# An attention stage: row maxima in tiles of 64 queries, and an output projection as three products

## The diff under test

The scores for the maxima are laid out in half tiles of 64 queries: each half of the PSUM partitions is filled by its own products, so that a late row has 192 keys in place of 256 and the mask tile is 64 wide. VectorE puts the parts' maxima together (join_max) and splits them into two bf16 parts before they are transposed, so that the transposition is three bf16 products with the identity and one copy of 16 rows follows, where two operations on 8 rows stood. The output projection becomes three fp32r products for each one in f32, of high and low parts of the sums and the weights; VectorE makes the product's high part, GpSimd makes the product again and subtracts the high part from it.

```diff
--- before.py
+++ after.py
@@ -21,6 +21,7 @@
 AX = mybir.AxisListType.X
 
 P = 128
+HP = P // 2
 B, S, E = 16, 256, 256
 H, D = 16, 16
 NX, FF, NAV = 8, 512, 128
...
@@ -70,7 +72,8 @@
         hN = sb("hN", [P, B * TT, E])
         ident = sb("ident", [P, P])
         identb = sb("identb", [P, P], BF16)
-        maskb = sb("maskb", [P, P], BF16)
+        maskb = sb("maskb", [P, HP], BF16)
+        upper = sb("upper", [P, 2])
         half = sb("half", [P, 2])
         stat = sb("stat", [P, 2, TT, 6])
         mv = sb("mv", [P, 2, TT, 2])
...
@@ -83,7 +86,7 @@
         idx8 = sb("idx8", [B // 2, 2, 8], U32)
         idxr = sb("idxr", [1, B], U32)
 
-        mB = sb("mB", [HU, 2, 2, S], BF16)
+        mB = sb("mB", [2 * HU, 2, S], BF16)
 
 
         early = ExitStack()
...
@@ -104,7 +107,8 @@
         w1H = sb("w1H", [P, CH, 3, E], F32R)
         w1L = sb("w1L", [P, CH, 3, E], F32R)
 
-        wp_sb = sb("wp_sb", [P, UPI, E])
+        wpH = sb("wpH", [P, UPI, E], F32R)
+        wpL = sb("wpL", [P, UPI, E], F32R)
         bqk_sb = sb("bqk_sb", [P, UPI, 2])
         bv_col = sb("bv_col", [P, UPI])
         bp_sb = sb("bp_sb", [P, E])
...
@@ -117,8 +121,13 @@
         OS = sb("OS", [P, 2, 2, S])
         AU = sb("AU", [P, 2, S])
         SC = sb("SC", [P, 2, S])
-        AC = sb("AC", [P, RING, S])
-        mx = sb("mx", [P, 2, TT * HU])
+        ACH = sb("ACH", [P, RING, S], F32R)
+        ACL = sb("ACL", [P, RING, S], F32R)
+        wp_sb = OS[:, 0:UPI, 1, :]
+        mx = sb("mx", [P, 2, TT, HU])
+        mxp = sb("mxp", [P, 2, TT, 2, HU], BF16)
+        mxe = sb("mxe", [P, 2, HU, 2])
+        mxl = sb("mxl", [P, 2, HU])
 
 
         cur[0] = 0
...
@@ -430,8 +443,11 @@
             for m in (ident, identb):
                 pool.affine_select(out=m[:, :], in_=m[:, :], compare_op=ALU.not_equal, fill=1.0, base=0,
                                    pattern=[[-1, P]], channel_multiplier=1).then_inc(s_cst, 1)
-            pool.affine_select(out=maskb[:, :], in_=maskb[:, :], compare_op=ALU.is_ge, fill=BIG, base=0,
-                               pattern=[[-1, P]], channel_multiplier=1).then_inc(s_cst, 1)
+            pool.wait_ge(s_cst, 20)
+            for i in range(2):
+                m = maskb[i * HP:(i + 1) * HP, :]
+                pool.affine_select(out=m, in_=m, compare_op=ALU.is_ge, fill=BIG, base=0,
+                                   pattern=[[-1, HP]], channel_multiplier=1).then_inc(s_cst, 1)
             pool.wait_ge(s_cst, CONSTANTS)
             pool.memset(KP[KQ:P, 0:2, :, :], 1.0).then_inc(s_ones, 1)
             pool.wait_ge(s_ones, 1)
...
@@ -478,10 +494,14 @@
 
             def normalise(u, n, k):
 
-                need(pool, s_rc, u - 1)
+                need(pool, s_ach, u - 1)
                 need(pool, s_wp, n - 1)
                 pool.sem_inc(s_turn, 1)
-                pool.tensor_tensor(AC[:, (k - 2) % RING, :], AU[:, k % 2, :], SC[:, k % 2, :], ALU.mult).then_inc(s_ac, 1)
+                au = AU[:, k % 2, :]
+                pool.tensor_tensor(au, au, SC[:, k % 2, :], ALU.mult).then_inc(s_prod, 1)
+                need(pool, s_prod, u - 1)
+                pool.sem_inc(s_turn, 1)
+                pool.tensor_tensor(ACL[:, (k - 2) % RING, :], au, ACH[:, (k - 2) % RING, :], ALU.subtract).then_inc(s_ac, 1)
 
             def select(u, g):
 
...
@@ -570,7 +590,7 @@
                 for g in range(4):
                     sp.dma_start(hN4[:, 4 * g:4 * g + 4, tt, :], rows[tt][:, 4 * g:4 * g + 4, :]).then_inc(s_x[tt][g], 16)
             sp.dma_start(w1_sb, w1).then_inc(s_wts, 16)
-            sp.dma_start(wp_sb[:, :, :], wp).then_inc(s_wts, 16)
+            sp.dma_start(wp_sb, wp).then_inc(s_wts, 16)
             sp.dma_start(bqk_sb[:, :, :], bqk).then_inc(s_wts, 16)
             for c in range(UPI):
                 for g in range(2):
...
@@ -591,7 +611,7 @@
                     need_sp(s_ms, u + 2)
                     for s in range(2):
                         sp.dma_start(QP[KQ + s:KQ + s + 1, (k + 1) % RING, :, :],
-                                     mB[:, (k + 1) % 2, s, :]).then_inc(s_mrow, 16)
+                                     mB[s * HU:(s + 1) * HU, (k + 1) % 2, :]).then_inc(s_mrow, 16)
                 w = u + 4
                 if unit_ok(w):
 
...
@@ -865,6 +885,9 @@
             for l in (2, 1, 0):
                 dve.memset(ROWS[l][:, 0, :, :], 0.0).then_inc(s_zero, 1)
             dve.memset(ONES, 1.0)
+            for i in range(2):
+                dve.memset(upper[i * HP:(i + 1) * HP, i:i + 1], 0.0)
+                dve.memset(upper[(1 - i) * HP:(2 - i) * HP, i:i + 1], FAR)
             dve.memset(DK, 0.0)
             dve.memset(CF, 0.0)
 
...
@@ -984,6 +1007,9 @@
                 if n == 2:
                     dve.wait_ge(s_bvw, 1)
                     tt_(bp_sb[:, :], bp_sb[:, :], S1[:, 0:E], ALU.add).then_inc(s_bpv, 1)
+                    dve.tensor_copy(wpH[:, :, :], wp_sb)
+                    dve.drain()
+                    tt_(wpL[:, :, :], wp_sb, wpH[:, :, :], ALU.subtract).then_inc(s_wps, 1)
                 if n + 1 < B:
                     expand(n + 1)
                 dve.wait_ge(s_y, n + 1)
...
@@ -1011,6 +1037,8 @@
                     inverse(u, n, k)
                 if odd and unit_ok(u + 1):
                     max_rows(u, k)
+                if unit_ok(u - 2):
+                    product(u, n, k)
                 if unit_ok(v):
                     row_max(v, k + 2, 0)
                 if not odd and image_ok(n + 3):
...
@@ -1018,6 +1046,7 @@
                     ln_stat(n + 3, b3, s_stat)
                 if unit_ok(v):
                     row_max(v, k + 2, 1)
+                    join_max(k % 2)
                 if isinstance(u, int) and u == UNITS - 1:
 
                     ffn_gl(0, 0)
...
@@ -1029,15 +1058,18 @@
                 b = (k + 1) % 2
                 need(dve, s_mt, u + 2)
                 need(dve, s_mrow, u * 32)
-                dve.tensor_scalar(mB[:, b, 0, :], S1[0:HU, 1024:1024 + S], -1.0, None, ALU.mult)
-                dve.drain()
-                dve.scalar_tensor_tensor(out=mB[:, b, 1, :], in0=S1[0:HU, 1024:1024 + S], scalar=-1.0,
-                                         in1=mB[:, b, 0, :], op0=ALU.mult, op1=ALU.subtract).then_inc(s_ms, 1)
+                dve.tensor_copy(mB[:, b, :], S1[0:2 * HU, 1024:1024 + S]).then_inc(s_ms, 1)
 
             def inverse(u, n, k):
 
                 need(dve, s_oc[k % 2], n * 32)
                 dve.reciprocal(SC[:, k % 2, :], SC[:, k % 2, :]).then_inc(s_rc, 1)
+
+            def product(u, n, k):
+
+                need(dve, s_rc, u - 1)
+                need(dve, s_wp, n - 1)
+                tt_(ACH[:, (k - 2) % RING, :], AU[:, k % 2, :], SC[:, k % 2, :], ALU.mult).then_inc(s_ach, 1)
 
             def low_part(u, n, k):
 
...
@@ -1060,12 +1092,25 @@
                 b = kv % 2
                 need(dve, s_p1, v * 4 + (2 * g + 1))
                 need(dve, s_mt, v - 1)
-                m = mx[:, b, :].rearrange("p (t h) -> p t h", t=TT)[:, :, GH * g:GH * (g + 1)]
-                dve.tensor_reduce(m[:, 1, :],
-                                  S1[:, 0:1024].rearrange("p (h q) -> p h q", h=GH), AX, ALU.max).then_inc(s_mx, 1)
+                hs = slice(GH * g, GH * (g + 1))
+                late = S1[:, 0:1024].rearrange("p (b c) -> p b c", b=2)[:, :, 0:6 * HP]
+                dve.tensor_reduce(mxl[:, b, hs].rearrange("p (b h) -> p b h", b=2),
+                                  late.rearrange("p b (h q) -> p b h q", h=2), AX, ALU.max).then_inc(s_mx, 1)
                 need(dve, s_p1, v * 4 + (2 * g + 2))
-                dve.tensor_reduce(m[:, 0, :],
-                                  S1[:, 1024:1536].rearrange("p (h q) -> p h q", h=GH), AX, ALU.max).then_inc(s_mx, 1)
+                dve.tensor_reduce(mxe[:, b, hs, :],
+                                  S1[:, 1024:1536].rearrange("p (h c q) -> p h c q", h=GH, c=2), AX, ALU.max).then_inc(s_mx, 1)
+
+            def join_max(b):
+
+                dve.drain()
+                for t, top in ((0, mxe[:, b, :, 1]), (1, mxl[:, b, :])):
+                    dve.scalar_tensor_tensor(out=mx[:, b, t, :], in0=mxe[:, b, :, 0], scalar=upper[:, t:t + 1],
+                                             in1=top, op0=ALU.add, op1=ALU.max)
+                dve.drain()
+                dve.tensor_scalar(mxp[:, b, :, 0, :], mx[:, b, :, :], -1.0, None, ALU.mult)
+                dve.drain()
+                dve.scalar_tensor_tensor(out=mxp[:, b, :, 1, :], in0=mx[:, b, :, :], scalar=-1.0, in1=mxp[:, b, :, 0, :],
+                                         op0=ALU.mult, op1=ALU.subtract).then_inc(s_mj, 1)
 
             expand(0)
             prologue(dve, synth, slot)
...
@@ -1173,6 +1218,7 @@
             ffn_xt(1, 1)
             ffn_in(2, 0)
             inverse(UNITS + 1, B, UNITS + 1)
+            product(UNITS + 1, B, UNITS + 1)
             ffn_rl(0, 0)
             ffn_gl(1, 1)
             ffn_fin(0, 0, 0)
...
@@ -1257,14 +1303,18 @@
```

(54 more changed lines are left out.)

## The computation

```python
def _L0_attn_ref(x, W1, b1, Wp, bp):          # B, S, E = 16, 256, 256; H = 16 heads of d = 16
    h = x @ W1 + b1
    h = jnp.swapaxes(h.reshape(B, S, H, 3 * d), 1, 2)
    q, k, v = (h[..., :d], h[..., d:2 * d], h[..., 2 * d:])
    w = jnp.einsum('bhqd,bhkd->bhqk', q, k) / dk
    mask = jnp.tril(jnp.ones((S, S), dtype=x.dtype))
    w = jax.nn.softmax(w * mask - (1.0 - mask) * NEG_BIG, axis=-1)
    a = jnp.einsum('bhqk,bhkd->bhqd', w, v)
    a = jnp.swapaxes(a, 1, 2).reshape(B, S, E)
    return a @ Wp + bp
...
h = _L0_tok_ref(x, ...)                       # wavelet mixing of 16 images of 256 x 256
h = h + _L0_attn_ref(_layernorm(h, axis=-1), ...)
h = h + _L0_ffn_ref(_layernorm(h, axis=-1), ...)   # one of 8 experts for each image
```

## Baseline

| what | value |
|---|---|
| time, median of 3 runs (lowest, highest) | 595.6 us (593.28, 597.12) |
| the profiled execution: time, span | 596.58 us, 594.8 us |
| TensorE (PE), busy share of the span | 86% |
| VectorE (DVE), ScalarE (ACT), GpSimd (POOL) | 64%, 57%, 56% |
| L1064, VectorE's maxima of the late scores | 64 of 1,200 ns |
| L1067, VectorE's maxima of the early scores | 64 of 679 ns |
| L1032 and L1034, VectorE's two row parts (100 to 400 us) | 31 of 379 ns, 31 of 413 ns |
| L484, GpSimd's normalisation (100 to 400 us) | 28 of 732 ns |

### Its profile

One profiled execution on the slowest core, in us unless ns is written; L12 is line 12 of the kernel. 1 busy time (PEld: TensorE's weight loads), 2 busy tenths in 40 slices (PEclk: granted clock), 3 DMA queues, 4 the chain that ended last, 5 costly groups with the idle time before them and its releaser, 6 DMA issues.

```text
span 594.8 us, 13543 instructions
## 1 busy us (share of the span) xinstructions
PE 510.7 (86%) x4494; PEld 425.8 (72%) x4494; DVE 381.4 (64%) x667; ACT 339.0 (57%) x544; POOL 333.4 (56%) x463
## 2 busy tenths in 40 slices
PE   2993888999999999999999997883566789999996
PEld 2692677778777787777877776562466788888885
DVE  6485546667777878777887787563246545665653
ACT  1200233377676776667766774625726558788771
POOL 8020224277777877778777774524365464756760
PEclk9896989999999999999999998987779989999998
DMA  8400023378578676786766855604042334444421
GB/s 247 167 2 0 1 53 63 55 126 129 111 116 128 108 118 112 110 133 107 114 113 106 129 125 104 97 28 169 1 161 90 106 100 144 149 141 159 141 71 36
DMA packets 75347, 62.02 MB, mean 104 GB/s; under 512 B 7296, under 2 KB 70832, under 8 KB 75312
## 3 DMA queue, kind: packets, MB, share of 16 engines
q1 hardware_dynamic: 74464, 61.37, 48.1%
q10 hardware_dynamic: 848, 0.19, 0.2%
HBM read 23.52 MB, written 4.19 MB: 47 GB/s over the span
## 4 chain that ended last, share of the span: by engine, by line
PE 61%; ACT 15%; DVE 9%; issue 8%; POOL 3%; DVEq 2%; ACTq 1%; POOLq 0%
PE PO L1316 6%; PE PM L1201 4%; PE S L1293 4%; PE PM L1396 4%; PE S L1266 4%; PE PM L1203 4%; PE PM L1202 4%; ACT S L823 3%; PE S L1262 3%; PE PO L1228 2%; PE S L1277 2%; PE S L1247 2%; PE S L1282 2%; ACT hN L812 2%; PE S L1297 2%
## 5 line engine op out<-in xcount | busy, mean ns | idle before, releaser
L494 POOL TENSOR_SCALAR_AFFINE_SELECT PT<-PT 128x512 f32<-128x512 f32 x128 | 78.6, 638 | 69.1 <-ACT PT L766 69.1
L766 ACT ACTIVATE PT<-S 128x1536 f32<-128x1536 f32 x64 | 92.7, 1449 | 11.7 <-PE S L1297 10.9
L1064 DVE TENSOR_REDUCE mx<-S 128x4 f32<-128x1024 f32 x64 | 76.8, 1200 | 28.4 <-PE S L1266 28.4
L509 POOL TENSOR_TENSOR wL<-farena,wH 128x1024 fp32r<-128x1024 f32 x16 | 35.3, 2204 | 47.1 <-ACT wH L786 47.1
L1316 PE MATMUL PO<-PT,Va 128*32 128x256 f32 (+1 forms) x1024 | 55.8, 336 | 4.0 <-POOL PT L494 4.0
L452 POOL TENSOR_TENSOR QR<-QF,QB 128x512 f32<-128x512 f32 x32 | 37.1, 1158 | 38.9 <-ACT QB L723 38.6
L1040 DVE RECIPROCAL SC<-SC 128x256 f32<-128x256 f32 x32 | 55.6, 1738 | 0.9 <-DMA SC<-OS 0.8
L1128 DVE TENSOR_TENSOR gL<-S,gH 128x512 fp32r<-128x512 f32 x32 | 22.0, 691 | 52.0 <-ACT gH L827 52.0
L1293 PE MATMUL S<-QK 98*128 98x256 bf16 x256 | 39.6, 278 | 10.4 <-ACT PT L766 10.2
L823 ACT ACTIVATE S<-S,farena 128x256 f32<-128x256 f32 x64 | 25.8, 441 | 39.6 <-PE S L1203 39.6
L1067 DVE TENSOR_REDUCE mx<-S 128x4 f32<-128x512 f32 x64 | 43.5, 679 | 5.4 <-PE S L1282 5.4
(11 more groups left out here) (197 smaller groups left out, 1555.9 us busy)
## 6 DMA issues: line engine op xcount, KB each, us to landing
QK<-QB SPq DMA_DIRECT2D x192, 128.0 KB, 3.9
farena<-in_wx SPq DMA_DIRECT2D x16, 515.0 KB, 3.6
farena<-in_wx SPq DMA_DIRECT2D x16, 512.0 KB, 3.7
hN<-in_x SPq DMA_DIRECT2D x8, 512.0 KB, 9.5
AU<-OS SPq DMA_DIRECT2D x32, 128.0 KB, 3.9
SC<-OS SPq DMA_DIRECT2D x32, 128.0 KB, 3.6
out_h<-farena SPq DMA_DIRECT2D x16, 256.0 KB, 2.2
QK<-mB SPq DMA_DIRECT2D x64, 4.0 KB
```

The lines of the kernel that those rows point to most:

```text
L494: pool.affine_select(out=v, in_=v, compare_op=ALU.is_ge, fill=0.0, base=0, pattern=[[0, GH], [1, P]], channel_multiplier=-1).then_inc(s_se ...
L766: nc.scalar.activation(PT[:, g, :], S2[:, :], ACT.Exp, scale=float(D) ** -0.5).then_inc(s_exp, 1)
L1064: dve.tensor_reduce(m[:, 1, :], S1[:, 0:1024].rearrange("p (h q) -> p h q", h=GH), AX, ALU.max).then_inc(s_mx, 1)
```

## Forecast, written ahead of the run

TensorE, at 18.34 us an image, looked like the bound, but GpSimd's release of the weighted sum would turn its gain into waiting: likeliest +0.1 us times some 15 images, about +1.5 us, 597 us; range 586 to 608.

## Timing with the edit

The edit cost 10.9% of the run time.

| | before | after |
|---|---|---|
| time, median of 4 runs | 594.44 us (593.18 to 597.12) | 659.4 us (659.36 to 660.26) |
| ratio, 95% interval | | 1.109 (1.1045 to 1.1134) |
| span of the profiled execution | 594.8 us | 658.5 us |
| granted TensorE clock, 180 to 360 us | 1.00 | 0.92 |
| TensorE busy, 180 to 360 us | 173.7 of 180 us | 163.2 of 180 us |

The change made the kernel 65 us slower. The image transpositions of the attention loop start between 68.9 and 354.7 us before the change and between 68.2 and 411.7 us after it, which is 57.7 us more; the way from there to the first transposition of the expert stage, in which the last images' attention ends, is 5.6 us longer (57.5 us before, 63.1 after). So the loss lies in the loop of attention.

What follows compares the result with a forecast made beforehand.

Steps and rivals of the forecast that it cites:

- VectorE gets one product more and a shorter row copy, which cancel, and the wait for the joined image even shrinks by about 0.2 us.: VectorE: added product about 0.4 us, row copy gives that back; odd unit: earlier projection hides about 0.2 us of wait.
- GpSimd releases the weighted sum, and there TensorE's gain is lost.: Even unit: GpSimd's selection ends about 0.5 us later, weighted sum starts about 0.3 us later; TensorE's gain becomes waiting.
- the predicted mechanism: GpSimd's doubled 0.74 us product and VectorE's added product delay the selection about 0.5 us, the weighted sum about 0.3 us.
- +0.1 was taken as likeliest and +0.4 as the most: Net change per image after TensorE's gain turns into waiting: between -0.3 and +0.4 us, likeliest +0.1, over some 15 images.
- TensorE saves 0.2 to 2 us an image.: TensorE's work per image: 1 to 2 us saved if halves overlap, about 0.2 us if short products cost a fixed 0.05.
- 0.4 was said: Output projection on TensorE: its 1.95 us gives way to twelve products, priced at 1.58 us, about 0.4 us less.
- The masks' 0.8 us: TensorE's mask products lose half their columns: about 0.1 us per pair, four late pairs and four wide early ones, some 0.8 us.
- If the halves overlap, 1 to 2 us are saved.: Score products on TensorE, two (late) or three (early) per head on half the columns: overlapping, TensorE saves 1 to 2 us an image.
- If a short product costs a fixed 0.05 us, as in the weighted sum, 0.2 us are saved.: TensorE's short products at 0.05 us each, like the weighted sum's sixteen (0.86 us): saving only about 0.2 us an image.
- Slower had 0.33: Chance given to the kernel becoming slower, beside 0.43 for within 1% and 0.24 for faster.
- short products that don't overlap and waits on top: Slow case on TensorE: short products don't overlap and the waits add 0.8 us, giving up to 608 us; slower had 0.33.

Runs made afterwards that it cites:

- the run with tiles of 128 queries: Changed kernel with tiles of 128 queries again, so no joins; split from SBUF, bf16 transposition and projection's part kept: 620.8 us, ratio 1.0425.

## Looking back

### Why the prediction was wrong

The prediction said 597 us, no change that matters; the change took 659.4 us, 65 us more.

**The main cause is four short VectorE operations on the maxima that stand ahead of the join of projection and image and wait there for GpSimd.** The reductions leave a few maxima for each query; two operations join them and two split them into bf16 parts. All four have their sources in SBUF and work on 8 or 16 elements of each partition. At their shortest they take about 0.2 us each. In odd units, where the chain for the next image runs through VectorE, three of the four meet a GpSimd operation and end 0.01 to 0.04 us after a GpSimd operation ends, so that they take 0.86, 0.76 and 0.61 us. From the first of them to the join of the image that is 2.57 us. VectorE joins the image only then, and TensorE, which needs the joined image gone from PSUM before it transposes the next one, stands idle for 2.1 us where it stood 0.3. After that idle time its granted clock falls to the lower level for a few microseconds, which adds up to 2.7 us to some images: those with the clock at 1.00 throughout take 21.6 us, others 22.8 and 24.3, with a mean of 22.9.

Two runs show it. With the joins rewritten as reductions and their result put in PSUM, from where the split reads it, and with GpSimd's work unchanged, none of the four waits, TensorE's wait is 0.39 us, the clock stays at 1.00 and the kernel takes 620.7 us: 38.7 us of the 65 are back. With the same operations only put behind the join of the image, the first of them still takes 0.78 us beside GpSimd, but TensorE's wait is 0.28 us, and the kernel takes 626.9 us: 32.5 us are back.

The Trainium skill states such a rule in "SBUF — State Buffer", section "Who interferes with whom": a VectorE instruction with two SBUF inputs, or one in a two-port mode, and a GpSimd instruction that reads SBUF shut each other out for a whole instruction, and `tensor_reduce` never takes part. The traces agree: ends 0.01 to 0.04 us apart in the changed kernel, and two reductions of 0.25 us together beside a busy GpSimd where the joins were reductions.

**The other parts of the loss.** About 25 us remain when the four operations no longer wait (620.7 us against 596.0). Half tiles with their joins make some 15 us of that: 620.7 us with half tiles and 605.9 us with tiles of 128 queries, both without those waits, but one run each, and the kernels before beside them took 596.0 and 597.9 us. Of the 14.8 us between them only 7.2 lie between the first and the last transposition of the loop (304.5 against 297.3 us), the rest ahead of it and at the end of attention. The projection's part alone costs 12.4 us (608.4 against 596.0, ratio 1.0207). The maxima's part alone makes 651.6 us, 53.7 above the 597.9 of the kernel before beside it. The parts don't simply add, since a wait of one hides in that of another.

Step by step:

- *VectorE gets one product more and a shorter row copy, which cancel, and the wait for the joined image even shrinks by about 0.2 us.* This is the step that failed. The sum put the operations that join and split the maxima at nothing: in the odd unit they take 2.57 us from the first one to the join of the image (274.82 to 277.39), and the wait for the joined image grew from 0.3 to 2.1 us. Even at 0.2 us each they would have been 0.8 us in a place where VectorE was next on TensorE's path.
- *GpSimd releases the weighted sum, and there TensorE's gain is lost.* In the changed kernel TensorE waits for GpSimd's selection for 0.9 us in all from 100 to 440 us, and 21 us for the join of the image. What decides is GpSimd's hold on VectorE, not its release of the weighted sum. With the projection's part alone the predicted mechanism is seen, 0.42 us of wait for the selection in an even unit, and an image about 0.75 us longer (19.1 against 18.34), where +0.1 was taken as likeliest and +0.4 as the most; TensorE also waits for the late maxima there (6.3 us from 100 to 440 us, 0.4 before), which the sum didn't have.
- *TensorE saves 0.2 to 2 us an image.* It works about 1.1 us longer. Of the terms, the projection was about right, 0.30 us saved where 0.4 was said (1.87 us from start to start, for which the sum took the row's 1.95). The masks' 0.8 us wasn't there: with half the columns the two late masks take 0.16 and 0.17 us, one ahead of each pair of heads, against 0.23 us for two in a row, and the early one takes 0.22 us as before. The products: eight late halves 0.56 us against 0.44 for four whole ones, twelve early parts 0.36 us against 0.22. A group is 0.36 us longer, and an image has four: 1.44, less 0.30.
- *If the halves overlap, 1 to 2 us are saved.* They do overlap: two late ones start within 0.004 us of each other and take 0.27 us together, where two whole ones take 0.38. What eats the gain lies where they take turns with the mask products, which fill the whole array. The first halves start 0.16 us behind a mask of 128 columns, while whole products of 128 keys follow each other every 0.055 us (four in 0.22 us). The next mask starts 0.18 us behind the last pair of halves, while a second pair follows the first after 0.10 us. That makes about 0.18 us for one turn. An estimate from these rows: three turns in a group, twelve in an image, some 2 us, more than the 1.44 by which the scores grew; by it half tiles without the turns would be shorter than whole ones. No run here leaves the turns out, so their cause is not shown. The Trainium skill, "TensorEngine Tiling (Array Packing)", section "Theoretical Speedup", gives up to twofold for a dimension of 64 or less; its "Key Properties" say that a change of tiling mode drains TensorE, which the 0.16 and 0.18 us would fit.
- *If a short product costs a fixed 0.05 us, as in the weighted sum, 0.2 us are saved.* This bound misread its row: the sixteen products of the weighted sum, 0.86 us, are not short ones of 0.05 us but four times four, each four starting within 0.02 us. Nor does the sum come out: at 0.05 us the twenty products of a group take 1.0 us against the 0.66 of the eight whole ones, 1.36 us more an image, beside 1.2 us saved on masks and projection.
- *Range and chances.* Slower had 0.33, and 608 us was the top of the range; of the mechanism that it was given there, short products that don't overlap and waits on top, the waits were true in kind, but the products overlap. Without the four operations' waits the loss is 25 us, twice what that range allowed; the other 39 us had no term in it.

### What to carry to other kernels

Price every new instruction, the short ones above all, at the place in its engine's order where it stands: four operations on 8 or 16 elements cost 32.5 to 38.7 us here because they stood ahead of the one on which TensorE waits and waited themselves. A VectorE operation with two SBUF inputs is to be costed with the rest of a GpSimd operation in front of it; where one of its inputs can lie in PSUM, or a reduction does the work, that goes away. Small tiles that overlap save nothing if a product on the whole array stands between every few of them: count these turns, and price them from rows of both kinds.

### What the runs showed of the hardware

- VectorE's two-input operations on 128x8 elements took 0.21 to 0.23 us at the shortest and up to 1.18 us beside a GpSimd operation (medians of 794 and 493 ns); two reductions with the same amount of output, the result in PSUM, took 0.25 us together beside a busy GpSimd.
- One operation of the same kind and shape, 128x16 from f32 to bf16, took 0.61 us beside GpSimd with its source in SBUF (1.12 us in the run with tiles of 128 queries) and 0.17 us with its source in PSUM.
- A wait of 2.1 us in each image, with TensorE busy around it, was followed by a stretch at the lower clock in some images and not in others: 0.68 of the clock from 278.20 to 283.60, 1.00 right after the wait that ended at 256.61. With waits of 0.28, 0.39 and 0.80 us the clock stayed at 1.00 from 180 to 360 us; in the run with waits of 0.98 and 1.66 us it was 0.97.
- Two products of 96x64 with 192 columns started within 0.004 us of each other, and a second such pair followed after 0.10 us; the next product on the whole array started 0.18 us behind the last pair. Four products of 128x32 started within 0.02 us of each other.
- A mask product with the identity took 0.22 us with 512 columns before the change, ahead of a product of 96x128, and 0.22 us with 256 after it, ahead of products of 96x64, from its start to that of the next product.
